# A mixture-of-experts stage worked off by per-expert token lists instead of by all experts on all tokens

## Reference, cut to the stage that changes

The whole kernel is a chain of eight stages over 4096 tokens of width 128: an encoder, this expert stage, and six more. Each stage adds its output to its input and normalises the sum. Of the eight experts, each token uses only the two with the largest gate logits.

## Time and profile before

| | before |
|---|---|
| median of three runs | 4342.16 us |
| profiled execution: its time / its span | 4348.48 us / 4346.5 us |
| expert stage (from its weight load to the next stage's load) | 1976 to 2522.5 us of the span |
| TensorE busy in the whole span | 3667.1 us (84%) |
| VectorE / ScalarE / GpSimd busy | 2546.5 / 1896.3 / 916.4 us |
| mean granted TensorE clock | 0.909 |
| DMA | 224.99 MB, mean 52 GB/s |

### The profile page before, as it was taken

How to read it: one execution, slowest core, us unless ns; L and a number is a source line. 1 busy time by engine, 2 the same in 40 slices (tenths; PEclk the granted TensorE clock), 3 DMA queues, 4 the chain that set the end, 5 groups by cost and what they waited for, 6 DMA issues and landing times. The chain is left out here.

```text
span 4346.5 us, 70835 instructions
## 1 busy us (share of the span) xinstructions
PE 3667.1 (84%) x27255; PEld 2539.1 (58%) x27255; DVE 2546.5 (59%) x6589; ACT 1896.3 (44%) x3053; POOL 916.4 (21%) x1212
## 2 busy tenths in 40 slices
PE   5999998998999999967999977677756667997996
PEld 3666676676666666655777745455535433443664
DVE  4866857857857757752222259888578561113663
ACT  2665665565565655643333345232222122331443
POOL 2324333333343242230000001000200230003321
PEclk8999998999999999998999988799867668997997
DMA  5524424424425425301000000000000000003330
GB/s 129 126 48 122 116 54 116 119 59 115 108 56 123 94 69 123 95 1 44 1 1 1 1 15 1 0 1 1 1 6 1 4 0 27 0 0 91 95 83 25
DMA packets 156739, 224.99 MB, mean 52 GB/s; under 512 B 16158, under 2 KB 136350, under 8 KB 139422
## 3 DMA queue, kind: packets, MB, share of 16 engines
q10 hardware_dynamic: 19656, 107.37, 11.2%
q1 hardware_dynamic: 136750, 113.11, 9.4%
HBM read 156.84 MB, written 60.82 MB: 50 GB/s over the span
## 5 line engine op out<-in xcount | busy, mean ns | idle before, releaser
L869 DVE TENSOR_REDUCE enc_mx<-psum 128x2 f32<-128x512 f32 (+1 forms) x1152 | 755.1, 684 | 159.0 <-PE psum L549 155.4
L1035 ACT ACTIVATE enc_e<-psum 128x1024 f32<-128x1024 f32 (+1 forms) x768 | 580.2, 808 | 404.1 <-PE psum L570 317.0
L549 PE MATMUL psum<-enc_ks,enc_qs 80*128 80x128 bf16 (+1 forms) x3072 | 461.7, 254 | 69.3 <-DVE enc_mx L869 55.2
L570 PE MATMUL psum<-enc_qs,enc_ks 83*128 83x256 bf16 (+1 forms) x3072 | 381.7, 249 | 27.5 <-DMA enc_qs<-enc_turned_max 18.9
L549 PEld LDWEIGHTS psum<-enc_ks,enc_qs 80*128 80x128 bf16 x3072 | 223.1, 100 | 190.7 <-DVE enc_mx L869 110.8
L583 PE MATMUL psum<-enc_e,enc_v 128*32 128x256 f32 (+1 forms) x6144 | 331.9, 334 | 0.0
L1917 ACT ACTIVATE moe_act_h<-psum 128x512 f32<-128x512 f32 x288 | 169.2, 598 | 306.1 <-PE psum L1791 305.9
L570 PEld LDWEIGHTS psum<-enc_qs,enc_ks 83*128 83x128 bf16 x3072 | 259.2, 99 | 66.1 <-DMA enc_qs<-enc_turned_max 19.9
L1813 PEld LDWEIGHTS psum<-par_s,moe_act_h 128*128 128x128 f32 x2304 | 269.7, 192 | 30.1 <-issue 28.5
L1880 DVE SCALAR_TENSOR_TENSOR moe_acc<-psum,moe_gates,moe_acc 128x128 f32<-128x128 f32 x256 | 72.1, 344 | 345.3 <-PE psum L1813 345.3
L1813 PE MATMUL psum<-par_s,moe_act_h 128*128 128x128 f32 x2304 | 272.6, 275 | 0.0
(11 more groups left out here) (484 smaller groups left out, 7046.8 us busy)
## 6 DMA issues: line engine op xcount, KB each, us to landing
enc_qs<-q_pieces ACTq DMA_DIRECT2D x234, 192.0 KB
enc_ks<-k_pieces ACTq DMA_DIRECT2D x234, 192.0 KB
k_pieces<-enc_pieces SPq DMA_DIRECT2D x240, 128.0 KB, 2.0
q_pieces<-enc_pieces SPq DMA_DIRECT2D x144, 128.0 KB, 2.0
enc_qs<-q_pieces SPq DMA_DIRECT2D x54, 192.0 KB
enc_ks<-k_pieces SPq DMA_DIRECT2D x54, 192.0 KB
rope_qs<-q_pieces ACTq DMA_DIRECT2D x39, 192.0 KB
rope_ks<-k_pieces ACTq DMA_DIRECT2D x39, 192.0 KB
```

The source lines that it names most:

```text
L549: last = T_.matmul(p1[f % 2][:, i * kw:(i + 1) * kw], qs[0:KEYED, slot, h, j * P:(j + 1) * P], ks[0:KEYED, slot, h, 0:kw], start=True, sto ...
L570: last = T_.matmul(p2[ch][:, g], ks[0:SCORED, slot, 4 * T + g, ch * P:(ch + 1) * P], qs[0:SCORED, slot, 4 * T + g, 0:n], start=True, stop= ...
L869: V.tensor_reduce(mx[:, u % 2, j * HEADS + h0:j * HEADS + h0 + n], p1[f % 2].rearrange("p (h k) -> p h k", h=n), AX_X, ALU.max)\
L1035: A.activation(e_of(T, ch), p2[ch], ACT.Exp, scale=HD ** -0.5).then_inc(s_e, 1)
```

```diff
+SLOT_T = 256
+SLOT_TILES = (2 * TOKENS + EXPERTS * (SLOT_T - 1)) // SLOT_T
+ROW_W = D + 2
...
+        wb, xt, xT = sb("wb", [P, 3, 2 * FC * P]), sb("xt", [P, 4, 2, ROW_W]), sb("xT", [P, 2, SLOT_T])
+        y = sb("y", [P, 3, 2, D])
...
         @block.sync
         def _(sp):
             W.start(sp)
...
+            def weights(t):
+                if t >= 3:
+                    sp.wait_ge(s_y, t - 2)
+                e = sp.value_load(expert_of[0:1, t:t + 1], min_val=0, max_val=EXPERTS - 1)
+                sp.dma_start(wb[:, t % 3], c.params["moe_w"][ds(e, 1)].rearrange("a p w -> p (a w)")).then_inc(s_w[t % 3], 16)
+
+            def rows(t):
+                if t >= 4:
+                    sp.wait_ge(s_ysc[(t - 4) % 3], 32 * ((t - 4) // 3 + 1))
+                at = sp.value_load(row_of[0:1, t:t + 1], min_val=0, max_val=SLOT_ROWS - SLOT_T)
+                sp.dma_start(xt[:, t % 4].rearrange("p r w -> p (r w)"),
+                             x_slots[ds(at, SLOT_T), :].rearrange("(p r) w -> p (r w)", p=P)).then_inc(s_x[t % 4], 16)
+
+            for t in range(3):
+                weights(t)
+            sp.wait_ge(s_scattered, 16 * 2 * GROUPS * TILES)
+            sp.wait_ge(s_filled, 16 * (EXPERTS + 1))
+            for t in range(3):
+                rows(t)
+            for t in range(3, SLOT_TILES):
+                weights(t)
+                rows(t)
+            for i in range(3):
+                sp.wait_ge(s_ysc[i], 32 * len(range(i, SLOT_TILES, 3)))
+            for g in range(GROUPS):
+                if g >= 2:
+                    sp.wait_ge(s_both, g - 1)
+                sp.dma_start(yin[:, g % 2].rearrange("p t k d -> p t (k d)"),
+                             y_rows[g * 2 * GROUP:(g + 1) * 2 * GROUP].rearrange("(t p k) d -> p t (k d)", t=TILES, k=2)).then_inc(s_yin[g % 2], 16)

         @block.gpsimd
         def _(pool):
+            G = nc.gpsimd
             for g in range(GROUPS):
-                N[g % 2].root(pool, g // 2)
+                if g == 0:
+                    pool.wait_ge(s_to, 1)
+                pool.wait_ge(s_xr, g + 1)
+                pool.wait_ge(s_index, g + 1)
+                for t in range(TILES):
+                    for k in range(2):
+                        G.indirect_dma_start(x_slots, bass.IndirectOffsetOnAxis(ap=index[:, g, k, t:t + 1], axis=0),
+                                             xr[:, k, g * TILES + t], None).then_inc(s_scattered, 16)
+            for t in range(SLOT_TILES):
+                pool.wait_ge(s_yev, t + 1)
+                for j in range(2):
+                    G.indirect_dma_start(y_rows, bass.IndirectOffsetOnAxis(ap=xt[:, t % 4, j, D + 1:D + 2].bitcast(U32), axis=0),
+                                         y[:, t % 3, j], None).then_inc(s_ysc[t % 3], 16)
+            for g in range(GROUPS):
+                N.root(pool, g)
+                N.centre(pool, g)
...
+            def turn_tile(t):
+                pe.wait_ge(s_x[t % 4], 16 * (t // 4 + 1))
+                if t >= 2:
+                    pe.wait_ge(s_xT, t - 1)
+                for j in range(2):
+                    last = T_.transpose(turn_bank(t)[:, j * P:(j + 1) * P], xt[:, t % 4, j, 0:D], c.ident)
+                last.then_inc(s_xTp, 1)
+
+            def up(t):
+                pe.wait_ge(s_w[t % 3], 16 * (t // 3 + 1))
+                pe.wait_ge(s_xT, t + 1)
...
+                for f in range(FC):
+                    last = T_.matmul(half_banks(t, f // 2)[:, (f % 2) * SLOT_T:(f % 2 + 1) * SLOT_T], wb[:, t % 3, f * P:(f + 1) * P], xT[:, t % 2],
+                                     start=True, stop=True)
...
+            def down(t):
+                pe.wait_ge(s_act, 2 * t + 2)
+                if t >= 2:
+                    pe.wait_ge(s_yev, t - 1)
+                for j in range(2):
+                    for f in range(FC):
+                        last = T_.matmul(y_bank(t)[:, j * D:(j + 1) * D], hid(t)[:, f, j * P:(j + 1) * P], wb[:, t % 3, (FC + f) * P:(FC + f + 1) * P],
+                                         start=(f == 0), stop=(f == FC - 1))
+                last.then_inc(s_y, 1)
...
+            for g in range(GROUPS):
+                find_place(g)
+                if g + 2 < GROUPS:
+                    turn_x(g + 2)
...
+            pe.wait_ge(s_index, GROUPS)
+            shared_up(0)
+            for g in range(GROUPS):
+                if g + 1 < GROUPS:
+                    shared_up(g + 1)
+                shared_down(g)
+            pe.wait_ge(s_silu, GROUPS * FC)
+            pe.wait_ge(s_acc, GROUPS)
+            turn_tile(0)
+            turn_tile(1)
+            up(0)
+            for t in range(SLOT_TILES):
+                if t + 1 < SLOT_TILES:
+                    up(t + 1)
+                if t + 2 < SLOT_TILES:
+                    turn_tile(t + 2)
+                down(t)
+            pe.wait_ge(s_xT, SLOT_TILES)
+            for g in range(GROUPS):
...
+                N.turn(pe, g, bank[1 + g % 2])

         @block.vector
...
+            choose(0)
+            for g in range(GROUPS):
+                if g + 1 < GROUPS:
+                    choose(g + 1)
+                give_place(g)
...
+            for t in range(SLOT_TILES):
+                dve.wait_ge(s_xTp, t + 1)
...
+                V.tensor_copy(xT[:, t % 2], turn_bank(t)[:, 0:SLOT_T]).then_inc(s_xT, 1)
+            for g in range(GROUPS):
+                dve.wait_ge(s_yin[g % 2], 16 * (g // 2 + 1))
+                V.tensor_tensor(both[:], yin[:, g % 2, :, 0], yin[:, g % 2, :, 1], ALU.add).then_inc(s_both, 1)
...
+                V.tensor_tensor(N.rows[:, g % 2], acc[:, g], both[:], ALU.add).then_inc(N.s_moved, 1)
+                N.statistics(dve, g)

         @block.scalar
...
+            def move_y(t):
+                act.wait_ge(s_y, t + 1)
+                if t >= 3:
+                    act.wait_ge(s_ysc[t % 3], 32 * (t // 3))
+                for j in range(2):
+                    last = A.activation(y[:, t % 3, j], y_bank(t)[:, j * D:(j + 1) * D], ACT.Copy, scale=xt[:, t % 4, j, D:D + 1])
+                last.then_inc(s_yev, 1)
...
+            for t in range(SLOT_TILES):
...
+                for h in range(2):
+                    act.wait_ge(s_up, 2 * t + h + 1)
+                    A.activation(hid(t)[:, 2 * h:2 * h + 2].rearrange("p f q -> p (f q)"), half_banks(t, h), ACT.Silu).then_inc(s_act, 1)
+                if t:
+                    move_y(t - 1)
```

More of the change, by code:

```diff
@@ L1 @@
+import itertools
 from contextlib import ExitStack
@@ L1734 @@
 FC = FF // P
+SLOT_T = 256
+SLOT_TILES = (2 * TOKENS + EXPERTS * (SLOT_T - 1)) // SLOT_T
+REGION = TOKENS + SLOT_T
+SPARE_TILES = SLOT_TILES - 2 * TOKENS // SLOT_T
+SLOT_ROWS = EXPERTS * REGION + SPARE_TILES * SLOT_T
+ROW_W = D + 2
+DUMPS = (EXPERTS + SPARE_TILES) * SLOT_T
 def experts(c, base):
@@ L1746, in experts @@
         W = load_stage(c, ctx, "s2")
[L1747 to L1750, removed]
-        act_h = sb("act_h", [P, 2, FC, GROUP])
-        acc = [sb("acc%d" % i, [P, TILES, D]) for i in range(2)]
@@ L1753, in experts @@
[L1753 to L1757, removed]
+        three = [P, TILES, EXPERTS]
+        full = [P, TILES, EXPERTS, EXPERTS]
+        logits, rank = sb("logits", [P, GROUPS * TILES, EXPERTS]), sb("rank", three)
@@ new lines, in experts @@
+        above, equal = sb("above", full), sb("equal", full)
+        top = sb("top", [P, TILES])
+        shifted, weight, first, second = (sb(n, [P, 2, TILES, EXPERTS]) for n in ("shifted", "weight", "first", "second"))
+        chosen = sb("chosen", [P, GROUPS * TILES, EXPERTS])
+        before = sb("before", [P, GROUPS * TILES + 1, EXPERTS])
+        place = sb("place", three)
+        mine = sb("mine", [P, 3, TILES, EXPERTS])
+        total, share = sb("total", [P, TILES]), sb("share", [P, 3, TILES])
@@ new lines, in experts @@
+        index = sb("index", [P, GROUPS, 2, TILES], U32)
+        xr = sb("xr", [P, 2, GROUPS * TILES, ROW_W])
+        acc = sb("acc", [P, GROUPS, TILES, D])
+        counts, tiles_of, starts = sb("counts", [P, EXPERTS]), sb("tiles_of", [P, EXPERTS]), sb("starts", [P, EXPERTS + 1])
+        over, sums = sb("over", [P, EXPERTS, TOKENS // SLOT_T]), sb("sums", [P, EXPERTS + 1, EXPERTS])
+        begun, begin_at = sb("begun", [P, SLOT_TILES, EXPERTS + 1]), sb("begin_at", [P, SLOT_TILES, EXPERTS + 1])
@@ new lines, in experts @@
+        s_turned_x, s_xr, s_to, s_logit = sem("x_turned"), sem("x_rows_moved"), sem("targets_written"), sem("logits_ready")
+        s_step, s_shifted, s_exp, s_chosen, s_place, s_index = (sem(n) for n in ("step", "shifted_ready", "exp_ready", "chosen_ready", "place_ready", "index_ready"))
+        s_scattered, s_filled, s_counted, s_table = sem("x_scattered"), sem("lists_filled"), sem("counted"), sem("table_ready")
+        s_h, s_silu, s_down, s_acc = sem("shared_hidden"), sem("shared_silu"), sem("shared_down"), sem("shared_added")
@@ L1758, in experts @@
```

(193 more changed lines are left out.)

50 lines of the change are left out of this document (35 added, 15 removed).

## The result

The change takes 4272.3 us (median of four runs, 4262.82 to 4281.95); the kernel before, on the same chip, 4343.49 us. The ratio is 0.9841, with a 95% interval of 0.9813 to 0.9868: 71 us, or 1.6%, faster. In the profiled executions (4348.48 and 4281.95 us) the stage lasts 546 us before and 482 us after, so 64 of the 66 us between them lie in this stage.

A forecast was written before the change was run, and what follows sets the result against it. It took the tiles to be bound by the scatter's chain over two tiles, not TensorE: 20 + 55 + 59 + 5 + 234 + 45 = 418 us instead of 546.5, a gain of 128 us, giving 4214 us, between 4130 and 4320.

The forecast's parts named there:

- TensorE bound before, and 59 us for the shared network: Expert stage: 525.75 of 532.5 us were TensorE matmuls before; the 8 shared runs left by the change take 59 us.
- The exposed beginning: Stage's start: some 20 us of load and logits, then about 55 us of ranking and placing while TensorE waits.
- the 1.2 us for GpSimd to issue one: Scatters: a guessed, unmeasured 1.2 us of GpSimd time to issue each indirect DMA.
- The failed step: The 39 tiles: a chain of 11.6 us over two tiles, near 6 us per tile, 234 us in all.
- the chain of the scatter: Tiles: a row buffer is free only when the scatter of four tiles earlier has landed; 11.6 us per two tiles.
- The end, put at 45 us: Stage's tail: last scatter, reload and eight normalisations at about 4 us each with the pipeline's filling, together 45 us.
- the 5 us set aside for the first tile: Between shared network and tiles: a 5 us term in the forecast's sum, not explained there.
- The way to a slower kernel: GpSimd: 3.5 us per indirect DMA issue makes a tile 8 us, time about 4420 us; chance of slower 0.14.

## Why the prediction was right in direction and too high in the gain

**The measured outcome and its main cause.** The kernel became 71 us faster, 4343.5 to 4272.3 us, since TensorE does 309 us of work in the expert stage instead of 526; the stage was bound by that work. It did not become some 200 us faster because each of the 39 tiles takes 8.2 us where its matmuls need about 4 (4.1 us per tile at a granted clock of 0.99, once the rows came earlier): SyncE, the engine that issues the loads, issues a tile's row load only behind its weight load, and that one waits for the down-matmuls three tiles earlier. With the row load issued first, and nothing else changed, the gain was 174 us instead of 71. Some 37 of these 103 us are the price of TensorE's lower clock while it waits.

**TensorE bound before, and 59 us for the shared network: right.** Before, TensorE was busy for 525.75 of the 532.5 us behind the weight load. After, the stretch of the shared network took 59.2 us.

**The exposed beginning: right in kind, somewhat too dear.** I had put 20 us for load and logits and 55 for ranking and placing; the stretches took 18.0 and 42.4 us. The 64 scatters started early, at 2004.4 us, and were over before the shared network was; the 1.2 us for GpSimd to issue one was a guess without a row behind it, so it was luck that it came near: one went out every 1.26 us.

**The failed step: 6 us per tile, 234 us in all.** The prediction took the tiles to be paced by the chain of the scatter, over two tiles: evacuation, two indirect DMAs, landing, row load, turn, down. That chain exists, and it was sized well (11.6 us for two tiles; with the row load issued first it bound, and took 10.6), but in the change it was not the one that ended last. I had read that the row load waits for the scatter of four tiles earlier, and had not read what stands ahead of it on the same engine. SyncE works off its program in order, so the wait in front of the weight load also holds the row load behind it. The chain is then down, 0.76 us, weight issue, 1.11 us, row issue, 3.3 us, turn, down, and it closes over one tile: 9.04 us for the tile whose down-matmuls end at 2266 us, 8.2 us on average. From 2110 to 2250 us SyncE waited 108 us for down-matmuls ahead of weight loads, and not once for a scatter. The tiles took 325.5 us, 91 more than predicted.

Four weight buffers instead of three, with the order kept, moved the wait away and gave nearly the same gain, 178 us. These two runs also let the rows land in 2.1 to 2.2 us instead of 3.2, as the weights no longer go out just ahead of them; that part, up to 42 us by estimate, is not separated from the wait. Delaying each scatter by 2.7 us cost nothing: the kernel even came out 31 us faster than the change, at a granted clock of 0.91 in the tiles. With TensorE kept busy by matmuls without use, the same delay left the time as it was, the tiles being some 10 us shorter and the end some 7 us longer. Row loads ahead of weight loads and six row buffers instead of four gave a gain of 196 us; there the weight load was held back by the row load's wait for the scatter.

The Trainium skill, page "DMA: Bandwidth & Descriptors", section "Anatomy of one DMA — SWDGE (gpsimd) path", says that a DMA's semaphore wait happens on the issuing sequencer, ahead of dispatch. The trace agrees: SyncE issued the row load 1.11 us behind the weight load for two tiles in a row (at 2259 and 2268 us), while the scatter that it also waits for had left GpSimd some 7 us before.

**A term that the prediction left out: TensorE's clock.** I had taken the tile's matmuls at the full clock. TensorE stood idle for 2.3 to 3.7 us in most tiles, waiting for rows, and the granted clock was 0.80 in the tiles' stretch; the 16 records of a tile's down-matmuls then took 2.6 to 3.6 us in most tiles instead of 1.95. They are a link of the chain, so the wait made itself longer. Ten matmuls without use, put into that wait, brought the clock to 0.99 and the gain from 71 to 108 us. Of the 103 us between the change and the run with the row load issued first, some 37 are thus the clock's part, and 66 the wait's own with the rows' earlier landing; with the row load issued first the clock was at 0.99 by itself.

The Trainium skill, page "TensorE: Matmul & The Clock Gate", section "HAM oscillation — how this bites in real kernels", describes a kernel in which TensorE waits for a DMA between its bursts of matmuls and falls to the lower clock again in every pass. The trace agrees in kind: 0.80 with the wait, 0.99 without it; but not in every pass, as the down-matmuls of some tiles still took 1.95 us.

**The end, put at 45 us: near.** From the last scatter to the next stage's first work there were 37.2 us. Summed up, beginning, shared network and end came out 27 us cheaper than predicted (the 5 us set aside for the first tile were not needed, its weights and rows being loaded ahead), and the tiles 91 dearer: 64 us of the stage's gain in the profile instead of 128.

**The way to a slower kernel, that GpSimd might need 3.5 us to issue one indirect DMA,** did not come about: 0.957 us each.

## What to carry to other kernels

When buffers are counted for prefetching, read the issuing engine's program as well. It works off its program in order, so a load is issued no sooner than the loads ahead of it: here three weight buffers made a fourth row buffer useless. Ask for the waits of the issuing engine itself, as they name the condition that holds. Put the load whose condition comes first ahead, or give both loads the same depth, and then look again at what stands behind. When a chain leaves TensorE idle, price the matmuls in it at the lower clock; removing the wait then gives back more than the wait.

## What the runs showed of the hardware

- An indirect DMA of 128 rows of about 512 bytes held GpSimd for 0.957 us, and the next one followed 0.3 us later: 1.26 us for 128 rows.
- From the end of TensorE's down-matmuls to SyncE's issue of a load at an address read from a table were about 0.75 us, and 1.11 us from one such load to the next.
- A row load of 130 KB landed in 3.2 us in the change, where 512 KB of weights had been issued just ahead and scatters ran beside it; in 2.8 us with the scatters delayed; and in 2.1 to 2.2 us with four weight buffers or with the rows issued first.
- Work without use made the kernel faster: ten matmuls per tile with an unused result, 89 us of TensorE time in all, raised the gain by 37 us, as the granted clock in the tiles rose from 0.80 to 0.99.
